# Turning normalised rows by a DRAM round trip and VectorE instead of TensorE, for part of the tiles, in a one-core attention and mixture-of-experts block

## What was changed

- x's tiles from number 11 on (21 tiles) are no longer turned by TensorE. SyncE writes the normalised tile to a DRAM buffer by quarters (pieces of 512 bytes) and, once that has landed, reads it back into the same SBUF tile, so that 32x32 blocks stand where VectorE's block transpose can finish the turn into a new tile `x32`; ScalarE and VectorE split `x32` instead of the PSUM bank.
- The attention's rows of tiles 0 to 19 go the same way, through `a32`.
- For these tiles VectorE's order in a step is: keys, turn of x, turn of `at`, statistics of x1, mapped keys, low part of `at`, low part of x, attention, normalisation. The low part of x came first in the step before. SyncE's list in a step begins with the two sends and ends with the two returns.
- Features now stand on partitions by fours (feature 4p + c at partition p, chunk c), so the weights, the gate weights and one bias are loaded in that order, and TensorE's remaining turns read with a stride of four.
- The four early gathers on GpSimd's queue are issued in three steps instead of one; some short warm-up matmuls are removed, and some waits of the routing counts are moved. With fewer TensorE instructions ahead of it, the loop over experts lies at another place in the program.

The diff:

```diff
--- before.py
+++ after.py
@@ -61,6 +61,8 @@
 
     normed_quads = normed.rearrange("t (b r) -> (t b) r", b=QUADS)
     QUAD = P // QUADS
+    x_quads = nc.dram_tensor("x_quads", [NTILES, QUADS * P * P], F32).ap()
+    a_quads = nc.dram_tensor("a_quads", [NTILES, QUADS * P * P], F32).ap()
     table = nc.dram_tensor("slot_table", [SLOTS + PAD_SLOTS, 2], F32).ap()
 
     ctx = ExitStack()
@@ -114,6 +116,7 @@
         xt_lo = sa("xt_lo", [P, KC, S], F32R)
         whi["q"], wlo["q"] = sa("wq_hi", [P, KC, D], F32R), sa("wq_lo", [P, KC, D], F32R)
         xn = sa("xn", [P, 2, D])
+        x32 = sa("x32", [P, D])
         kt = sa("kt", [P, D])
         ke = sa("ke", [P, D])
         kp = sa("kp", [P, 2, D])
@@ -129,6 +132,7 @@
         with ExitStack() as before_attention:
             stage = sb("stage", [P, 2, 2048], F32, before_attention)
         at = sa("at", [P, 2, D])
+        a32 = sa("a32", [P, D])
         at_hi = sa("at_hi", [P, 2, KC, P], F32R)
         at_lo = sa("at_lo", [P, 2, KC, P], F32R)
         x1 = sa("x1", [P, 2, D])
@@ -197,7 +201,11 @@
         st_hi, st_lo = n_("st_hi"), n_("st_lo")
         stats_done, mv_done, ve_done, rstd_done = n_("stats_done"), n_("mv_done"), n_("ve_done"), n_("rstd_done")
         xn_done, bo_added = n_("xn_done"), n_("bo_added")
+        x_sent, x_back = n_("x_sent"), n_("x_back")
+        x_turned = n_("x_turned")
         xt_full, xt_hi_done, xt_lo_done = n_("xt_full"), n_("xt_hi_done"), n_("xt_lo_done")
+        a_sent, a_back = n_("a_sent"), n_("a_back")
+        a_turned = n_("a_turned")
         att_full, att_hi_done, att_lo_done = n_("att_full"), n_("att_hi_done"), n_("att_lo_done")
         k_full, kt_done, km_done, ke_done, kp_done = n_("k_full"), n_("kt_done"), n_("km_done"), n_("ke_done"), n_("kp_done")
         v_full, v_read, v_done = n_("v_full"), n_("v_read"), n_("v_done")
@@ -243,6 +251,9 @@
         N_ATT = B * QC
 
         MATRICES = "vkqo"
+        BY_FOURS = "vkqo"
+        X_QUADS = 11
+        A_QUADS = 20
         MATRIX_STEPS = (2, 2, 5, 8)
 
         STATS, NORM, TURN_X, VK, KV, QUERY = 0, 1, 2, 3, 4, 6
@@ -260,6 +271,7 @@
         LANDED = 6
         EARLY_BATCHES = 2
         EARLY_TABLE = (EARLY_BATCHES - 1) * NT + ROUTE + LANDED
+        EARLY_GATHERS = {EARLY_TABLE + 1: (0, 1), EARLY_TABLE + 2: (2,), EARLY_TABLE + 3: (3,)}
         EARLY_TURN = {EARLY_TABLE + 4: (0, 1), EARLY_TABLE + 6: (2, 3)}
         EARLY_LOADS = {NTILES + VK: 0, NTILES + VK + 3: 1, NTILES + VK + 6: 2, NTILES + VK + 9: 3}
         EARLY_W1 = {EARLY_TABLE + 2: 0, EARLY_TABLE + 9: 1}
@@ -408,9 +420,37 @@
                     sp.wait_ge(x1_done, v - RRING + 1)
                 sp.dma_start(xr[:, v % RRING, :], xrows[v // NT, v % NT]).then_inc(r_landed[v % RRING], 16)
 
+            def x_done(v):
+
+                return 16 * (v - X_QUADS + 1)
+
+            def send_x(v):
+
+                sp.wait_ge(xn_done, v + 1)
+                sp.dma_start(x_quads[v].rearrange("(b p r) -> p b r", b=QUADS, p=P),
+                             xn[:, v % 2, :].rearrange("p (b r) -> p b r", b=QUADS)).then_inc(x_sent, 16)
+
+            def return_x(v):
+
+                sp.wait_ge(x_sent, x_done(v))
+                sp.dma_start(xn[:, v % 2, :], x_quads[v].rearrange("(p d) -> p d", p=P)).then_inc(x_back, 16)
+
+            def send_a(v):
+
+                sp.wait_ge(at_done, v + 1)
+                sp.dma_start(a_quads[v].rearrange("(b p r) -> p b r", b=QUADS, p=P),
+                             at[:, v % 2, :].rearrange("p (b r) -> p b r", b=QUADS)).then_inc(a_sent, 16)
+
+            def return_a(v):
+
+                sp.wait_ge(a_sent, 16 * (v + 1))
+                sp.dma_start(at[:, v % 2, :], a_quads[v].rearrange("(p d) -> p d", p=P)).then_inc(a_back, 16)
+
             def load_half(m, w, half):
 
-                sp.dma_start(matrix_half(m, half), w[256 * half:256 * (half + 1), :].rearrange("(c p) d -> p c d", p=P)) \
+                by_fours = w.rearrange("(p c) d -> p c d", c=KC)[:, 2 * half:2 * half + 2, :]
+                in_turn = w[256 * half:256 * (half + 1), :].rearrange("(c p) d -> p c d", p=P)
+                sp.dma_start(matrix_half(m, half), by_fours if MATRICES[m] in BY_FOURS else in_turn) \
                     .then_inc(st_landed[2 * (m % 2) + half], 16)
 
             def load_matrix(m, w):
@@ -440,7 +480,7 @@
                     .then_inc(tab_stored, 16)
 
             load_x(0)
-            sp.dma_start(gw[:, :, 0:E], gate_w.rearrange("(c p) e -> p c e", p=P)).then_inc(gw_landed, 16)
+            sp.dma_start(gw[:, :, 0:E], gate_w.rearrange("(p c) e -> p c e", c=KC)).then_inc(gw_landed, 16)
             load_half(0, wv_t, 0)
             load_x(1)
             load_half(0, wv_t, 1)
@@ -450,7 +490,7 @@
             sp.dma_start(bvb[:], bv.partition_broadcast(P)).then_inc(small_landed, 16)
             sp.dma_start(bob[:], bo.partition_broadcast(P)).then_inc(small_landed, 16)
             with nc.allow_non_contiguous_dma(reason="512 biases"):
-                sp.dma_start(bot[:], bo.rearrange("(c p) -> p c", p=P)).then_inc(small_landed, 16)
+                sp.dma_start(bot[:], bo.rearrange("(p c) -> p c", c=KC)).then_inc(small_landed, 16)
                 sp.dma_start(bqt[:], bq.rearrange("(c p) -> p c", p=P)).then_inc(small_landed, 16)
             load_x(3)
             load_matrix(2, wq_t)
@@ -473,6 +513,10 @@
                 sp.dma_start(b2_cur[:], b2v.rearrange("a d -> (a d)").partition_broadcast(P)).then_inc(b2_landed, 16)
 
             for t in range(1, STEPS):
+                if t - NUM in range(0, A_QUADS):
+                    send_a(t - NUM)
+                if t - 1 in range(X_QUADS, NTILES):
+                    send_x(t - 1)
                 if tile_at(t, -3) is not None:
                     load_x(t + 3)
                 if t == 4:
@@ -488,6 +532,10 @@
                 for lag, tiles in ((OUT + 1, range(0, FRESH)), (OUT + 2, range(FRESH, NTILES))):
                     if t - lag in tiles:
                         store_normed(t - lag)
+                if t - 1 in range(X_QUADS, NTILES):
+                    return_x(t - 1)
+                if t - NUM in range(0, A_QUADS):
+                    return_a(t - NUM)
                 if t == NTILES + VK:
                     sp.wait_ge(k_full, NTILES)
                 if t in EARLY_LOADS:
@@ -711,7 +759,8 @@
                         pool.wait_ge(x1n_stored[i], 16 * (EARLY_BATCHES * NT // 2))
                     pool.wait_ge(xg_cleared, 1)
                     pool.wait_ge(tabg_landed, 32)
-                    for h in range(BT):
+                if t in EARLY_GATHERS:
+                    for h in EARLY_GATHERS[t]:
                         nc.gpsimd.indirect_dma_start(
                             out=xg[:, h, :], out_offset=None, in_=normed[0:EARLY_BATCHES * S, :],
                             in_offset=bass.IndirectOffsetOnAxis(ap=tab_g[:, h, 0:1].bitcast(I32), axis=0),
@@ -850,6 +899,18 @@
                 if split:
                     w2_split(e + 1, 7)
 
+            def x_hi(src, v):
+
+                if v >= 8:
+                    act.wait_ge(q_full, KC * (v // 4 - 1))
+                split_hi(src, xt_hi[:, :, P * (v % NT):P * (v % NT + 1)], xt_hi_done)
+
+            def a_hi(src, v):
+
+                if v >= 2:
+                    act.wait_ge(o_full, v - 1)
+                split_hi(src, at_hi[:, v % 2], att_hi_done)
+
             def gate_turned(c):
 
                 act.wait_ge(wot_full, c + 1)
@@ -888,10 +949,9 @@
                     matrix_hi(0, 0)
                 v = tile_at(t, TURN_X)
                 if v is not None:
-                    act.wait_ge(xt_full, v + 1)
-                    if v >= 8:
-                        act.wait_ge(q_full, KC * (v // 4 - 1))
-                    split_hi(bank[0], xt_hi[:, :, P * (v % NT):P * (v % NT + 1)], xt_hi_done)
+                    if v < X_QUADS:
+                        act.wait_ge(xt_full, v + 1)
+                        x_hi(bank[0], v)
                 if t == MATRIX_STEPS[0]:
                     matrix_hi(0, 1)
                     act.wait_ge(gw_landed, 16)
@@ -910,11 +970,9 @@
                     nc.scalar.activation(whi["o"][:, :, D:DE],
                                          bank[6][:, 0:KC * E].rearrange("p (c e) -> p c e", e=E), ACT.Copy).then_inc(wog_hi, 1)
                 v = tile_at(t, TURN_A)
-                if v is not None:
-                    act.wait_ge(att_full, v + 1)
-                    if v >= 2:
-                        act.wait_ge(o_full, v - 1)
-                    split_hi(bank[7], at_hi[:, v % 2], att_hi_done)
+                if v is not None and v >= A_QUADS:
+                    act.wait_ge(att_full, v - A_QUADS + 1)
+                    a_hi(bank[7], v)
                 for lag, tiles in ((OUT + 1, range(0, FRESH)), (OUT + 2, range(FRESH, NTILES))):
                     if t - lag in tiles:
                         normalize_x1(t - lag)
@@ -932,6 +990,14 @@
```

(89 more changed lines are left out.)

## The program it belongs to

```python
# attention on layer-normalised rows
q = heads(xn @ q_w.T + q_b); k = heads(xn @ k_w.T + k_b); v = heads(xn @ v_w.T + v_b)
qp = elu(q) + 1.0
kp = elu(k) + 1.0
kv = einsum('bhsd,bhse->bhde', kp, v)
z = einsum('bhsd,bhd->bhs', qp, kp.sum(axis=2))[..., None]
attn = einsum('bhsd,bhde->bhse', qp, kv) / (z + 1e-6)
x = x + (attn as rows) @ o_w.T + o_b
# experts on layer-normalised rows
gates = softmax(layernorm(x) @ gating_w)
topk_w, topk_idx = top_k(gates, 2)        # each expert takes at most its capacity of tokens
h = maximum(rows_of_expert @ w1 + b1, 0)
x = x + sum over the two experts of norm_w * (h @ w2 + b2)
```

## Where the time went without the edit

| | before |
|---|---|
| median of 3 runs | 2005.79 us (1998.54 to 2007.47) |
| profiled execution, its own time | 1995.85 us |
| its span | 1994.2 us |
| PE busy | 1957.6 us (98%) |
| PEld busy | 1728.9 us (87%) |
| DVE busy | 979.7 us (49%) |
| ACT busy | 629.0 us (32%) |
| POOL busy | 792.1 us (40%) |
| hardware DMA queue q1 | 112.13 MB, 18.4% of 16 engines' span |
| mean granted TensorE clock | 0.993 of full speed |

### Profiler output for the unedited kernel

How to read it: one execution, slowest core, us unless ns; L and a number is a source line. 1 busy time by engine, 2 the same in 40 slices (tenths; PEclk the granted TensorE clock), 3 DMA queues, 4 the chain that set the end, 5 groups by cost and what they waited for, 6 DMA issues and landing times.

```text
span 1994.2 us, 29787 instructions
## 1 busy us (share of the span) xinstructions
PE 1957.6 (98%) x10302; PEld 1728.9 (87%) x10303; DVE 979.7 (49%) x1800; ACT 629.0 (32%) x977; POOL 792.1 (40%) x972
## 2 busy tenths in 40 slices
PE   8999999999999999999999999999999999999996
PEld 8899999988889989998998788889888988988995
DVE  5455675667634554356434533454346345445442
ACT  4433333345322332233222322332224223223321
POOL 2122225265754453364336143243361460550641
PEclk9999999999999999999999999999999999999998
DMA  7211213146321532064204412342044143243321
GB/s 192 71 53 65 85 65 81 64 101 205 88 50 24 169 81 26 16 153 101 27 19 117 114 29 59 99 97 28 17 116 116 26 116 104 38 99 101 58 42 21
DMA packets 124177, 156.32 MB, mean 78 GB/s; under 512 B 37329, under 2 KB 70225, under 8 KB 124113
## 3 DMA queue, kind: packets, MB, share of 16 engines
q1 hardware_dynamic: 93744, 112.13, 18.4%
q0 software_dynamic: 30368, 43.35, 13.1%
HBM read 113.32 MB, written 42.10 MB: 78 GB/s over the span
## 4 chain that ended last, share of the span: by engine, by line
PE 96%; DVE 1%; issue 1%; DMA 1%; ACT 0%; POOL 0%; SPq 0%; POOLq 0%; DVEq 0%; ACTq 0%
PE bank L1535 18%; PE bank L1538 18%; PE bank L1539 18%; PE pair_v L1535 8%; PE pair_v L1539 8%; PE pair_v L1538 8%; PE pair_o L1539 5%; PE pair_o L1535 5%; PE pair_o L1538 5%; PE bank L1545 1%; PE bank L1660 1%; PE pair_o L1756 1%; PE pair_v L1756 1%; DMA bqt<-L_attn_q_b_dram 1%; PE pair_o L1660 0%
## 5 line engine op out<-in xcount | busy, mean ns | idle before, releaser
L1084 DVE CAST h_hi<-h 128x512 fp32r<-128x512 f32 x320 | 140.5, 439 | 764.0 <-ACT h L813 763.9
L642 POOL DMA_INDIRECT out_dram<-ys,tab_s x80 | 136.4, 1705 | 653.4 <-DVE ys L1077 633.9
L609 POOL DMA_INDIRECT xg<-normed,quad_rows x304 | 306.1, 1007 | 103.4 <-issue 86.9
L1538 PE MATMUL bank<-w_lo,h_hi 128*128 128x512 f32 x752 | 295.1, 392 | 0.0
L1539 PE MATMUL bank<-w_hi,h_lo 128*128 128x512 f32 x752 | 294.7, 392 | 0.0
L1535 PE MATMUL bank<-w_hi,h_hi 128*128 128x512 f32 x752 | 293.0, 390 | 0.1
L813 ACT ACTIVATE h<-bank,b_cur 128x512 f32<-128x512 f32 x160 | 110.2, 689 | 508.5 <-PE bank L1539 508.2
L813 ACT ACTIVATE h<-pair_v,b_cur 128x512 f32<-128x512 f32 x160 | 110.3, 689 | 492.9 <-PE pair_v L1539 492.9
L1535 PE MATMUL bank<-et_hi,w_hi 128*128 128x384 f32 (+1 forms) x640 | 229.5, 359 | 7.7 <-issue 6.6
L1086 DVE TENSOR_TENSOR h_lo<-h,h_hi 128x512 fp32r<-128x512 f32 x320 | 223.3, 698 | 11.0
L1539 PE MATMUL bank<-et_hi,w_lo 128*128 128x384 f32 (+1 forms) x640 | 228.1, 356 | 0.0
(11 more groups left out here) (271 smaller groups left out, 3700.6 us busy)
## 6 DMA issues: line engine op xcount, KB each, us to landing
w_raw<-L_ffn_w_dram SPq DMA_DIRECT2D x128, 512.0 KB, 3.9
xb<-_attn_hidden_states_dram SPq DMA_DIRECT2D x32, 256.0 KB, 2.8
xr<-_attn_hidden_states_dram SPq DMA_DIRECT2D x32, 256.0 KB, 3.2
out_dram<-x SPq DMA_DIRECT2D x32, 256.0 KB, 3.5
normed<-x1n SPq DMA_DIRECT2D x32, 256.0 KB, 3.7
xg<-normed,quad_rows POOLq DMA_INDIRECT x304, 2.6
normed<-zrow SPq DMA_DIRECT2D x1, 2048.0 KB, 8.4
out_dram<-zrow SPq DMA_DIRECT2D x1, 2048.0 KB, 14.2
```

The source lines that it names most:

```text
L609: nc.gpsimd.indirect_dma_start(out=xg[:, h, P * a:P * (a + 1)], out_offset=None, in_=normed_quads, in_offset=bass.IndirectOffsetOnAxis(ap= ...
L642: nc.gpsimd.indirect_dma_start(out=out, out_offset=bass.IndirectOffsetOnAxis(ap=tab_s[:, h, 0:1].bitcast(I32), axis=0), in_=ys[:, h, :], i ...
L1084: ve_.tensor_copy(h_hi[:, mm % 4, :], h32[:, mm % 2, :]).then_inc(h_split_hi, 1)
L1538: mm_(out_, lh, rl, start=False, stop=False, skip_group_check=shared)
```

## Expected

TensorE was taken to bound the pipeline; the 24.6 us freed would be lost to waits in two cycles. Twenty steps add +2 to +28 us, likeliest +13, less about 2 for gathers: 2017 us, 8 in 10 between 1995 and 2040.

## Measured

Run time went up by 1.3%.

The changed kernel took 2029.81 us (median of 10 runs, 2020.27 to 2033.26), the kernel before 2000.01 us (median of 10 runs beside them, 1995.9 to 2007.47): ratio 1.0129, 95% interval 1.0104 to 1.0153. It is slower.

A forecast was written before the change was run, and what follows sets the result against it.

The forecast's parts named there:

- TensorE sets the end of the pipeline: Pipeline of steps: TensorE is never idle between 120 and 400 us, at 13.98 us from V product to V product.
- A turn holds TensorE for 0.60 us, 41 turns for 24.6 us: TensorE's pipeline: six turns hold it 3.60 us, so removing 41 frees 24.6 us, nearly all in twenty steps.
- the step that is left: Twenty steps losing both turns: 12.8 us a step would be left on TensorE, before any new waits.
- a cycle of 14.1 us: K product to next V product: VectorE's 5.6 us plus 8.5 us from V to K's end; TensorE waits 1.3 us a step.
- a second cycle of about the same length: x's send and return through DRAM: meets the next transpose with under 1 us to spare; 0 to 1.3 us a step.
- the sum: Over twenty steps: +2 to +28 us, likeliest +13, less about 2 us from spreading the gathers.
- The rest of the change costs nothing but the gathers' gain: Outside the DRAM route: only about 2 us gained from the gathers, and a few us either way from the loop's place.
- Spreading the early gathers gains about 2 us: Early gathers: issuing them spread out takes about 2 us off the time.
- The loop over experts keeps its time: Loop over experts: it keeps its work; its new place may shift it a few us either way.

## Looking back

### Why the prediction was right in its outcome, and which of its steps were off

The prediction was slower, likeliest 2017 us, 1995 to 2040; it was measured at 2029.81 us, ratio 1.0129 to a kernel before of 2000.01 us. The range held it, with some luck: slower by over 0.5% had a chance of only one half, and the 2017 us stand on 2005.79 us, the median of 3 runs of the kernel before, so that they say 11 us more where 29.8 us were measured. Point by point:

- *TensorE sets the end of the pipeline, so every turn taken from it is gained at first.* Right. Before, TensorE was busy for 253.8 of the 254 us from 146 to 400 us. With only the attention's rows by DRAM, steps went from 14.03 to 13.55 us and no new wait came.
- *A turn holds TensorE for 0.60 us, 41 turns for 24.6 us.* Mis-sized. By steps with all turns on TensorE, without the attention's and without x's (14.03, 13.55 and 13.56 us), a turn is worth 0.48 us, 41 about 19.5 us. The busy time of a turn runs on into the next matmuls (a turn that began at 260.53 us and counts 0.60 us was followed by an output product at 260.88 us); start to start is what the engine gives back. The prediction counted 12.8 us as the step that is left; the shortest measured one is 13.07 us.
- *x's low part stands behind keys, two block transposes, statistics, mapped keys and the attention's low part, which closes a cycle of 14.1 us with the V product.* Right: undisturbed steps took 14.22 us, with 5.38 us of VectorE between keys and V product where 4.8 us lay before and 4.3 us would be left without the attention's turn. TensorE waited 27.1 us in 20 steps, 1.36 us each (1.3 was said). With that low part moved forward in VectorE's list the shortest steps took 13.07 us. VectorE was busy for only 9.43 us of such a step, so it is its order and not its load that sets this cycle.
- *The round trip through DRAM makes a second cycle of about the same length, for 0 to 1.3 us a step.* Right in mechanism. VectorE waited 10.2 us for seven late returns, the longest trip from the send's issue to the transpose took 11.0 us, and putting the returns ahead of four other transfers shortened x's return from 3.8 to 2.7 us. Beyond the 14.22 us floor the 18 steps lost 274.0 - 18 x 14.22 = 18.0 us, 1.0 us each, so the size was inside the range, though not all of it is the round trip's: four steps with a late return and nothing else lose 8.0 us, and with the returns first 3.6 us of the 18.0 went (270.4 us for the 18 steps).
- *Missing from the sum: steps in which VectorE has more to do, and TensorE's clock.* When a batch's state or its choice of experts is due, VectorE's list is longer, and the DRAM route leaves no slack for it: three such steps without a late return lose 2.8 us; before, none took more than 0.9 us over the usual step. And after waits of 2.6 and 4.1 us TensorE ran part of the next step at 1.2 GHz: from 190 to 200 us the granted clock was 0.83, from 360 to 370 us 0.66. The two steps took 15.80 and 16.91 us with no late return in them, 4.3 us over the floor.
- *The rest of the change costs nothing but the gathers' gain.* Wrong: with every turn on TensorE and all else of the change kept, the pipeline ended 7.7 us later than in the kernel before.
- *Spreading the early gathers gains about 2 us.* Wrong. The first turn of gathered rows waited 3.0 us for the last gather, in the kernel before not at all; TensorE's pauses of 5.4 us next to it stayed. That it is the spreading is read from this wait, and was not tried alone.
- *The loop over experts keeps its time, a few us either way.* Right in the profiles: 1508.5 us before and 1508.8 us after, from the last output product to the end.

The main cause of the measured loss, stated outright: both DRAM routes together load one VectorE list and one DMA queue that lie on a cycle through TensorE. With the attention's rows alone by DRAM the pipeline ended 11.2 us earlier than with all turns on TensorE, with x alone 6.1 us earlier, with both 20.4 us later (by medians of the times: 10.7 and 8.6 us less, 16.8 us more). No single place explains it: with x's low part moved forward in VectorE's list the pipeline ended 4.6 us earlier, with the returns moved forward in SyncE's list 5.7 us, neither clear of the scatter of the times, with both 9.6 us, which is clear. Even then it ended 10.8 us later than with no DRAM route, TensorE now waiting for VectorE's state, queries and attention rows. Part of those 10.8 us may come from moving the returns itself: it brought GpSimd's addition to the residual beside 13 of VectorE's instructions, which took 9.0 us longer in all; how much of that TensorE waited for is not shown. The other 7.7 us of the 28.2 us came with the rest of the change (a later start by 1.2 us, the gathers' 3.0 us, 1.6 us at tile 8 that comes and goes, and 0.05 us a step).

What stays open: how much of the 18 us above the floor would go with each cause removed alone, since one wait brings the next; what both orders would gain if GpSimd's addition kept clear of VectorE's list; and why TensorE pauses 4 or 14 us at the loop's entry.

The Trainium skill's page "VectorE: DVE Perf Modes", section "The three transpose paths", says that VectorE transposes 32x32 blocks and does not span them, where TensorE does a full 128x128. The trace agrees as far as it shows: the turn needed send and return by quarters beside a block transpose of 1.09 to 1.17 us. The Trainium skill's page "DMA: Bandwidth & Descriptors", section "Latency and other measured facts", gives the latency of an HBM access as 0.2 us on average and 2 us at high load. A return here landed in 3.8 us by the median and 6.7 us at most; no run here parts access latency from queueing.

### What to carry to other kernels

An engine at 49% may still have no room where it matters: before work is moved onto it, find the instruction whose result the busy engine waits for next, and add up what stands ahead of it in the list and the cycle that it closes (here 5.4 us into a gap of 4.3 us). Price what is taken away by start to start of the engine that loses it, not by its busy time. Moves that each gain can lose together when they share a list and a queue, so try each alone and then together. And a transfer moved back in a queue moves the work that waits for it: look what that work now runs beside.

### What the runs showed of the hardware that was not expected

- Four 128x128 float32 turns among other matmuls count 0.60 us busy and give back 0.48 us.
- After a wait of 4.06 us matmuls of the V product started 0.23 us apart instead of 0.12, at a granted clock of 0.66 over 10 us.
- Entering the loop over experts TensorE paused 3.75 us (before), 3.96 us (after), 4.0 and 4.8 us (two of the experiments) or 12.7 to 14.7 us (the other four) by the longest pause of the chain, with the same loop. It fits the two groups, some 10 us apart, in which the times of most of these kernels lie.
- VectorE's low parts and mapped keys on tiles in SBUF took up to 1.76 us instead of 0.68 while GpSimd added two SBUF tiles of 128x512: 13 times with both orders changed, 6 times with the returns first alone, each time beside that addition. In the kernel before, seven low parts read from PSUM ran beside the same addition for over 0.6 us and kept 0.68 to 0.69 us. Not every instruction beside it was slow, and it was not tried alone.
